# Cross-attention with grouped heads: five key tiles of each step added by transfers into neighbour tiles, attention's loops written out

## The chip, the cores and the metric

The kernel runs on one core of a Trainium2 chip. Its time is device microseconds (us) of one execution, from launch to the last result; the time of a kernel is the median of its runs. The core has five engines that run side by side and meet at semaphores: TensorE (PE, matrix products into PSUM), VectorE (DVE), ScalarE (ACT), GpSimd (POOL) and SyncE (SP, which issues most transfers), and 16 DMA engines.

## The reference

Cross-attention with grouped queries, all in float32: 4 batches, 1024 queries and 1601 keys of width 1024, 32 query heads of width 32 that share 8 key heads, 4 to each.

```
q = x @ Wq + bq;  k = ctx @ Wk + bk;  v = ctx @ Wv + bv
scores = einsum('bkgld,bksd->bkgls', q, k) / sqrt(32) + mask
attn   = softmax(scores, axis=-1)
out    = einsum('bkgls,bksd->bkgld', attn, v)
x1     = out @ Wo + bo + x
return layernorm(x1) * gamma + beta
```

The mask of this case is zero everywhere. The kernel looks at it once on the chip and takes, on TensorE, its unmasked list of work.

## The kernel before, in words

Three stages follow one another: the projections (to about 780 us), attention (`attend`, to about 3550 us) and the output projection with its norm (to the end). The change touches attention alone.

Attention is done in 64 steps. A step is one batch, one half of the queries (`LQ` = 512) and one key head, with its `G` = 4 query heads. Four steps are a quad (`QUAD`), and there are 16 quads. A step takes the 1601 keys in `ST` = 13 tiles of 128 (the last has 65). For each tile and each of the four heads TensorE makes a logit tile, keys on the partitions (letter `L`, 52 in a step). ScalarE writes its exponent into a quarter of the tile's `weights` buffer (128 x 4 x 512). When the four are there, TensorE multiplies the buffer with v into `mixed` (letter `M`, 13 in a step). The maxima that the softmax subtracts are found one step and more ahead, from score tiles (`S`, 32 in a step) that VectorE reduces; they are turned once a step (`T`) and brought by ScalarE, VectorE and a small transfer of SyncE into the next step's query tile.

The softmax also needs the sum of the weights over all keys. The 13 buffers of a step are first added up elementwise, and one group of products with ones (`P`, `denominators`) then sums over the partitions. That adding up is GpSimd's work, and is what is changed:

- Tiles 0, 1, 3, 4, 6, 7, 9, 10 and 12 (`POOL`) are added by eight additions on GpSimd into `sum_pool` (line 736).
- Tiles 5, 8 and 11 are added by transfers that accumulate (`accum_op=ALU.add`, 1 MB each, line 747) into the buffer of tile 2, the base; each waits for the one before it.
- A fourth such transfer, `merge` (line 754), adds the base to `sum_pool`. It is issued after the first addition of the next step, and `denominators` waits for it.

A `weights` buffer may be written again when its mix is done and its tile has been added. There are eight: two for the base, a ring of 4 for `POOL` and a ring of 2 for the others (`BASES`, `RINGS`). ScalarE waits for both at the first head of each tile (`exponents`).

The order of TensorE's work in a step is written out by hand in `ORDER`, and ScalarE follows the same string. Each engine runs its list in order:

```
ORDER = "LLLSLSLLSLMSLLSLMMSLLSLLSLSLLSLMMSLLSLLSLSLLSLMMSLLSLLSLSLLSLPMMLSLSLLLSLSTMMLLSLLSLSLLSLSLLSLMMSLS"
```

Its first `M` is tile 12 of the step before (`FIRST_MIX` = 1), so the later ones are tiles 0, 1; 2, 3; 4, 5; 6, 7 (just behind `P`); 8, 9 (behind `T`); 10, 11. ScalarE copies the finished `mixed` of a step once, early in the next step (line 1038).

On TensorE, ScalarE and VectorE the first and the last quad are written out and the fourteen between are a hardware loop, `Fori(1, NQUAD - 1)`. GpSimd loops over eight steps at a time, `Fori(1, NLQ - 1)`. SyncE loops over batches. It loads q, k and v three steps ahead: q and k when the last logit of the step is done, v when its last mix is.

At the very end `last_denominators` doesn't wait for all additions: the tiles from `LATE` = 10 on go to TensorE one by one.

Of the kernel before, what the change touches and what calls it, by code (L numbers as in the profile page):

```python
# [462 lines left out]
def attend(nc, mask_flat, q_dram, k_dram, v_dram, a_dram, d_dram, r_dram, wo_dram, ident, mask_size, qk_store, wo_spare, wo_in):  # L463
# [1 line left out]
    NQUAD = NSTEP // QUAD  # L465
    NROW = G * LQ // P
    LEAD = 6
    REST = (2, 5, 8, 11)
    POOL = tuple(st for st in range(ST) if st not in REST)
    RINGS = (4, 2)  # L470
    BASES = 2
    LATE = 10
    NPOOL = len(POOL) - 1

    ORDER = "LLLSLSLLSLMSLLSLMMSLLSLLSLSLLSLMMSLLSLLSLSLLSLMMSLLSLLSLSLLSLPMMLSLSLLLSLSTMMLLSLLSLSLLSLSLLSLMMSLS"
    FIRST_MIX = 1
# [25 lines left out]

    def ring(st):

        return (POOL, RINGS[0], BASES) if st in POOL else (REST[1:], RINGS[1], BASES + RINGS[0])

    def buffer(s, st):

        if st == REST[0]:
            return s % BASES  # L510
        tiles, size, first = ring(st)
        return first + (s * len(tiles) + tiles.index(st)) % size

    def tile_before(s, st):

        if st == REST[0]:
            return s - BASES, st
        tiles, size, _ = ring(st)
        n = s * len(tiles) + tiles.index(st) - size
        return n // len(tiles), tiles[n % len(tiles)]  # L520

    with ExitStack() as held:
        def sb(name, shape, dt=F32):
# [15 lines left out]
        weights = [sb(f"weights{i}", [P, G, LQ]) for i in range(BASES + sum(RINGS))]  # L539
# [31 lines left out]
        exp_done = sem("exp_done")  # L571
        pool_added = sem("pool_added")
        pool_seen = sem("pool_seen")
        rest_added = sem("rest_added")
        rest_merged = sem("rest_merged")
        mix_done = sem("mix_done")
        mixed_copied = sem("mixed_copied")
        denom_done = sem("denom_done")
# [138 lines left out]
        @block.gpsimd  # L717
        def _(pool):

            nc.gpsimd.memset(ones[:], 1.0).then_inc(const_done, 1)  # L720
            for i, k in enumerate(k_sb):
                pool.wait_ge(const_done, 1 + i)
                nc.gpsimd.memset(k[STACK:SHIFT, :].bitcast(F32), 1.0).then_inc(const_done, 1)

            def add(quad, s, n):

                step, st = quad * QUAD + s, POOL[n + 1]
                w = min(P, S - st * P)
                pool.wait_ge(exp_done, quad * (QUAD * ST * G) + (s * ST + st + 1) * G)
                if n == 0:  # L730
                    pool.wait_ge(denom_done, step + 1)
                    first = weights[buffer(s, POOL[0])]
                else:
                    pool.wait_ge(pool_added, step * NPOOL + n)
                    first = sum_pool[s % 2]
                nc.gpsimd.tensor_tensor(sum_pool[s % 2][0:w], first[0:w], weights[buffer(s, st)][0:w], ALU.add).then_inc(pool_added, 1)  # L736

            def add_rest(quad, s, k):

                step, st = quad * QUAD + s, REST[k]  # L740
                pool.wait_ge(exp_done, quad * (QUAD * ST * G) + (s * ST + st + 1) * G)
                if k == 1:
                    pool.wait_ge(mix_done, quad * (QUAD * ST) + (s * ST + REST[0] + 1 + MIX0))
                else:
                    pool.wait_ge(rest_added, step * (16 * (len(REST) - 1)) + 16 * (k - 1))
                pool.sem_inc(pool_seen, 1)
                pool.dma_start(weights[buffer(s, REST[0])][:], weights[buffer(s, st)][:], accum_op=ALU.add).then_inc(rest_added, 16)  # L747

            def merge(step, s):

                pool.wait_ge(pool_added, step * NPOOL + NPOOL)
                pool.wait_ge(rest_added, step * (16 * (len(REST) - 1)) + 16 * (len(REST) - 1))
                pool.sem_inc(pool_seen, 1)
                pool.dma_start(sum_pool[s % 2][:], weights[buffer(s % QUAD, REST[0])][:], accum_op=ALU.add).then_inc(rest_merged, 16)

            def sums(quad, s, first=False, last=False):
                for n in range(NPOOL):
                    if last and POOL[n + 1] >= LATE:
                        break
                    for k, st in enumerate(REST):  # L760
                        if k and POOL[n] < st < POOL[n + 1]:
                            add_rest(quad, s, k)
                    add(quad, s, n)
                    if n == 0 and not first:
                        merge(quad * QUAD + (s - 1), s - 1)
# [18 lines left out]
            def queries(a, first=False, final=False):  # L784
                with pool.If(any_mask > 0):
                    clamp_exp(a)
                for n in range(KVH):
                    if n >= KVH - 2 and not final:
                        with pool.If(any_mask > 0):
                            clamp_max(a + 1, range(0, 2) if n == KVH - 2 else range(2, NLT))  # L790
                    sums(a * (KVH // QUAD) + n // QUAD, n % QUAD, first and n == 0, final and n == KVH - 1)

            with pool.If(any_mask > 0):
                clamp_max(0, range(NLT))
            queries(0, first=True)
            with pool.Fori(1, NLQ - 1) as a:
                queries(a)
            queries(NLQ - 1, final=True)

        @block.tensor  # L800
        def _(pe):
# [87 lines left out]

            def denominators(step, s):  # L890

                pe.wait_ge(rest_merged, step * 16 + 16)
                sum_heads(logit[SUMS % BANKS], ones[:], sum_pool[s % 2], P, True, True).then_inc(denom_done, 1)

            def last_denominators():

                bank, s = logit[SUMS % BANKS], QUAD - 1
                pe.wait_ge(exp_done, NSTEP * ST * G)
                for st in range(LATE, ST):
                    w = min(P, S - st * P)  # L900
                    sum_heads(bank, ones[0:w, :], weights[buffer(s, st)], w, st == LATE, False)
                pe.wait_ge(rest_added, (NSTEP - 1) * (16 * (len(REST) - 1)) + 16 * sum(st < LATE for st in REST[1:]))
                sum_heads(bank, ones[:], weights[buffer(s, REST[0])], P, False, False)
                pe.wait_ge(pool_added, (NSTEP - 1) * NPOOL + sum(st < LATE for st in POOL[1:]))
# [27 lines left out]
            def steps(masked):  # L932
# [3 lines left out]
                    if m == NROW + 1:  # L936
                        turn(0, 0)
                quad_steps(0, masked, first=True)
                with pe.Fori(1, NQUAD - 1) as quad:
                    quad_steps(quad, masked)  # L940
                quad_steps(NQUAD - 1, masked, last=True)
                for tile in range(QUAD * ST - FIRST_MIX, QUAD * ST):
                    mix(NQUAD - 1, tile)
# [11 lines left out]
        def _(dve):  # L955
# [41 lines left out]
                if m == NROW + 3:  # L997
                    copy_lo(0)
            quad_steps(0, first=True)
            with dve.Fori(1, NQUAD - 1) as quad:  # L1000
                quad_steps(quad)
            quad_steps(NQUAD - 1, last=True)

# [1 line left out]
        def _(act):  # L1005
# [3 lines left out]
            def exponents(quad, s, u):  # L1009
# [2 lines left out]
                before, old = tile_before(s, st)  # L1012
                if h == 0 and not (isinstance(quad, int) and quad == 0 and before < 0):

                    if st == REST[0]:
                        act.wait_ge(rest_merged, quad * (16 * QUAD) + (16 * before + 16))
                    else:
                        act.wait_ge(mix_done, quad * (QUAD * ST) + (before * ST + old + 1 + MIX0))

                        if old in POOL:  # L1020
                            act.wait_ge(pool_added, quad * (QUAD * NPOOL) + (before * NPOOL + max(POOL.index(old), 1)))
                        else:
                            act.wait_ge(rest_added, quad * (QUAD * 16 * (len(REST) - 1)) + 16 * (before * (len(REST) - 1) + REST.index(old)))
# [37 lines left out]

            copy_hi(0, None, 0)
            quad_steps(0, first=True)
            with act.Fori(1, NQUAD - 1) as quad:
                quad_steps(quad)
            quad_steps(NQUAD - 1, last=True)
            copy_mixed(NQUAD - 1, QUAD - 1)
# [242 lines left out]
```

## Time and profile before

| | us |
|---|---|
| runs: lowest, median, highest | 3944.19, 3960.93, 3966.63 |
| the profiled execution's own time | 3947.47 |
| its span, first to last instruction | 3945.8 |
| TensorE products busy | 3808.5 (97%) |
| GpSimd busy | 2893.7 (73%) |
| VectorE busy | 2496.9 (63%) |
| ScalarE busy | 2036.8 (52%) |
| GpSimd's additions, line 736, chained | 446 at 4.74 |
| the accumulating transfers, lines 747 and 754 | 191 and 63, 1 MB each |
| mean granted TensorE clock | 0.969 |

The profile is of one execution. Busy time is the time in which an engine had an instruction under way; on TensorE the ends are modelled, so a share near 100% does not say that it runs at its peak. An idle time is put down to what ended it, "issue" where nothing that the profile shows did.

### The profile page before, as it was taken

Reading aid. Unit: us, or ns where it says so; the run is one execution under the profiler, and the core shown is the slowest. Engines: PE = TensorE matmul, PEld = TensorE weight load, DVE = VectorE, ACT = ScalarE, POOL = GpSimd, SP = SyncE. Lnnn points to the kernel's source line nnn. Section 1 sums busy time; section 2 is a strip of 40 time slices with the busy share of each in tenths; the row PEclk is TensorE's granted clock in tenths of the full one; section 3 lists DMA queues with packets and bytes.
Section 4 is the critical chain, followed back from the end, with each engine's and each line's share of the span. In section 5 each row is a group of like instructions: output and inputs, shape, how many; then the busy total and the mean of one; then the engine's idle time right before and its main releaser. Section 6 shows DMA issues by size and latency. Waiting matters only on the chain. (4 is left out here: it accounts for less than half of the span.)

```text
span 3945.8 us, 66424 instructions
## 1 busy us (share of the span) xinstructions
PE 3808.5 (97%) x20306; PEld 2404.1 (61%) x20306; DVE 2496.9 (63%) x2904; ACT 2036.8 (52%) x3854; POOL 2893.7 (73%) x1104
## 2 busy tenths in 40 slices
PE   8999999699999999999999999999999999997998
PEld 7998888455555555555555555555555555536887
DVE  3334445387767776777777667676766767735665
ACT  2222212136666666666666666666666666661110
POOL 1111111149999999999999999899989999994655
PEclk9999999879999999999999999999999999998999
DMA  5435555746766676666676676667667667667664
GB/s 178 144 133 184 201 202 202 242 92 140 153 149 135 142 158 136 147 144 142 143 156 145 136 155 136 136 141 155 141 136 155 136 147 154 147 142 224 183 195 128
DMA packets 294206, 613.22 MB, mean 155 GB/s; under 512 B 131696, under 2 KB 168688, under 8 KB 261360
## 3 DMA queue, kind: packets, MB, share of 16 engines
q0 software_dynamic: 58080, 337.15, 38.2%
q1 hardware_dynamic: 232528, 265.54, 24.7%
q10 hardware_dynamic: 3264, 6.29, 0.4%
q8 instruction: 184, 3.01, 0.3%
q14 instruction: 150, 1.23, 0.1%
HBM read 244.50 MB, written 96.99 MB: 87 GB/s over the span
## 5 line engine op out<-in xcount | busy, mean ns | idle before, releaser
L968 DVE TENSOR_REDUCE half_max<-score 128x1 f32<-128x800 f32 (+1 forms) x2048 | 1895.4, 985 | 789.3 <-PE score L821 787.3
L1026 ACT ACTIVATE weights<-logit 128x512 f32<-128x512 f32 (+1 forms) x3328 | 1736.0, 602 | 851.9 <-PE logit L866 825.6
L736 POOL TENSOR_TENSOR sum_pool<-sum_pool,weights 128x2048 f32<-128x2048 f32 x446 | 2114.5, 4741 | 41.3 <-ACT weights L1026 22.7
L821 PE MATMUL score<-qk_store 96*128 96x400 f32 (+1 forms) x4096 | 1227.2, 382 | 15.4 <-DMA qk_store<-k_parts 10.5
L866 PE MATMUL logit<-qk_store 98*128 98x512 f32 (+1 forms) x3328 | 1204.4, 420 | 37.8 <-issue 35.6
L821 PEld LDWEIGHTS score<-qk_store 96*128 96x128 f32 x4096 | 702.4, 194 | 580.4 <-DVE half_max L968 401.3
L876 PE MATMUL mixed<-weights,v_sb 128*32 128x512 f32 x6656 | 823.2, 609 | 0.7 <-ACT weights L1026 0.7
L866 PEld LDWEIGHTS logit<-qk_store 98*128 98x128 f32 (+1 forms) x3328 | 618.2, 188 | 279.0 <-issue 149.7
L876 PEld LDWEIGHTS mixed<-weights,v_sb 128*32 128x32 f32 x6656 | 178.5, 110 | 401.4 <-ACT weights L1026 223.2
L736 POOL TENSOR_TENSOR sum_pool<-weights 128x2048 f32<-128x2048 f32 x64 | 303.9, 4749 | 108.3 <-ACT weights L1026 103.7
L450 POOL DMA_DIRECT2D q_parts<-o_hi x64 | 34.6, 540 | 302.5 <-DMA q_parts<-o_lo 147.8
L1188 PE MATMUL acc<-qk_store,a_hi 128*128 128x512 f32 x576 | 186.8, 396 | 25.8 <-DVE a_lo L1223 25.8
L347 ACT ACTIVATE o_hi<-summed,bq_scaled 128x512 fp32r<-128x512 f32 x64 | 44.1, 688 | 301.5 <-PE summed L259 274.4
L325 ACT CAST t_hi<-turned 128x512 fp32r<-128x512 f32 x168 | 95.3, 583 | 141.3 <-PE turned L254 141.2
L747 POOL DMA_DIRECT2D weights<-weights x191 | 165.9, 868 | 1.1 <-DMA weights<-weights 1.1
L407 DVE TENSOR_SCALAR full<-summed,bq_scaled 128x512 f32<-128x512 f32 x64 | 48.1, 751 | 185.9 <-ACT o_hi L347 185.9
L1277 POOL TENSOR_TENSOR total<-total,beta_row 128x1024 f32<-128x1024 f32 x32 | 100.4, 3137 | 76.0 <-DVE total L1244 76.0
L1270 POOL TENSOR_TENSOR total<-total,bo_row 128x1024 f32<-128x1024 f32 x32 | 90.2, 2826 | 85.5 <-DMA total<-in_x 85.3
L456 POOL DMA_DIRECT2D v_rows<-v_store x52 | 28.0, 539 | 159.9 <-DMA v_rows<-v_store 111.3
L1188 PEld LDWEIGHTS acc<-qk_store,a_hi 128*128 128x128 f32 x576 | 109.2, 190 | 53.2 <-issue 26.7
L372 DVE TENSOR_TENSOR t_lo<-turned,t_hi 128x512 fp32r<-128x512 f32 x168 | 113.0, 685 | 43.3 <-ACT t_hi L325 43.0
L259 PE MATMUL summed<-t_hi,wq_hi 128*128 128x512 f32 x512 | 134.6, 404 | 0.0
(87 smaller groups left out, 2766.0 us busy)
## 6 DMA issues: line engine op xcount, KB each, us to landing
weights<-weights POOLq DMA_DIRECT2D x191, 1024.0 KB, 7.6
sum_pool<-weights POOLq DMA_DIRECT2D x63, 1024.0 KB, 7.5
qk_store<-q_parts SPq DMA_DIRECT2D x192, 256.0 KB, 4.1
qk_store<-k_parts SPq DMA_DIRECT2D x192, 200.1 KB, 6.8
rows<-in_ctx SPq DMA_DIRECT2D x26, 1024.0 KB, 5.2
landing<-in_mask_Bx1xSxS_ff SPq DMA_DIRECT2D x32, 800.5 KB, 5.4
rows<-in_x SPq DMA_DIRECT2D x16, 1024.0 KB, 5.3
q_parts<-o_hi POOLq DMA_DIRECT2D x64, 256.0 KB, 2.6
```

The costliest lines, as they stand in the source:

```text
L259: last = nc.tensor.matmul(acc, lhs, rhs, start=(n == 0), stop=(n == len(pairs) - 1))
L325: nc.scalar.copy(t_hi[par][:, t, :], turned[t % 2][:]).then_inc(hi_done, 1)
L372: nc.vector.tensor_tensor(t_lo[par][:, t, :], turned[t % 2][:], t_hi[par][:, t, :].bitcast(F32), ALU.subtract).then_inc(lo_done, 1)
L736: nc.gpsimd.tensor_tensor(sum_pool[s % 2][0:w], first[0:w], weights[buffer(s, st)][0:w], ALU.add).then_inc(pool_added, 1)
L747: pool.dma_start(weights[buffer(s, REST[0])][:], weights[buffer(s, st)][:], accum_op=ALU.add).then_inc(rest_added, 16)
L821: last = nc.tensor.matmul(score[j][:, c, 0:w], q_sb[buf][0:STACK, h, lt * P:(lt + 1) * P], k_sb[buf][0:STACK, start:start + w], start=True ...
L866: last = nc.tensor.matmul(bank[0:w, :], k_sb[s][:, keys], q_sb[s][:, h, :], start=True, stop=not masked, skip_group_check=masked)
L876: last = nc.tensor.matmul(out[h * HD:(h + 1) * HD, :], lhs, rhs[0:w, h, :], start=start, stop=stop)
L968: nc.vector.tensor_reduce(half_max[m // NROW % 2][:, k % G, k // G, j:j + 1], score[j][:, :, 0:HALVES[j][2]], mybir.AxisListType.XY, ALU.m ...
L1026: nc.scalar.activation(weights[buffer(s, st)][0:w, h, :], logit[u % BANKS][0:w, :], ACT.Exp).then_inc(exp_done, 1)
L1188: last = nc.tensor.matmul(acc[j * NT + t][:, n, :], a[:, k, cols], w[k][:, out_cols], start=(k == 0 and m == 0), stop=(k == KVH - 1 and m ...
L1277: nc.gpsimd.tensor_tensor(total[r][:], total[r][:], beta_row[:], ALU.add).then_inc(final, 1)
```

## The change

The 13 tiles are split anew. Five pairs (`PAIRS`) are made: tile 1 is added into the buffer of tile 0, 4 into 3, 7 into 6, 9 into 8 and 11 into 10, each by one accumulating transfer issued by GpSimd (`accumulate`). It waits until the second tile's exponents are done and the first tile's mix is done. The transfers no longer wait for one another. Tiles 2, 5 and 12 stay plain. GpSimd then makes seven additions over 0, 2, 5, 3, 6, 8, 12 and 10 in this order (`ADDED`); one that takes a pair's buffer waits for its transfer. Base and `merge` are gone, and `denominators` waits for the seventh addition. The eight `weights` buffers become three rings: 4 for the tiles that take (`TAKES`), 2 for those that give (`GIVES`), 2 for the plain ones. `last_denominators` takes tiles 10, 11, 12, the buffer of tile 8 (with 9) and `sum_pool`.

The hardware loops of attention are written out on ScalarE, VectorE and GpSimd, and on TensorE for the unmasked list; SyncE's loop and TensorE's masked one stay.

```diff
-    REST = (2, 5, 8, 11)
-    POOL = tuple(st for st in range(ST) if st not in REST)
-    RINGS = (4, 2)
-    BASES = 2
+    PAIRS = ((0, 1), (3, 4), (6, 7), (8, 9), (10, 11))
+    TAKES = tuple(p for p, _ in PAIRS)
+    GIVES = tuple(r for _, r in PAIRS)
+    PLAIN = tuple(st for st in range(ST) if st not in TAKES + GIVES)
+    ADDED = (0, 2, 5, 3, 6, 8, 12, 10)
+    NP = len(PAIRS)
+    NPOOL = len(ADDED) - 1
+    RINGS = (4, 2, 2)
...
+            def accumulate(quad, s, i):
+
+                p, r = PAIRS[i]
+                pool.wait_ge(exp_done, quad * (QUAD * ST * G) + (s * ST + r + 1) * G)
+                pool.wait_ge(mix_done, quad * (QUAD * ST) + (s * ST + p + 1 + MIX0))
+                pool.sem_inc(pool_seen, 1)
+                pool.dma_start(weights[buffer(s, p)][:], weights[buffer(s, r)][:], accum_op=ALU.add).then_inc(pair_sem(s, i), 16)
...
             def add(quad, s, n):
-                step, st = quad * QUAD + s, POOL[n + 1]
+                step, st = quad * QUAD + s, ADDED[n + 1]
                 w = min(P, S - st * P)
-                pool.wait_ge(exp_done, quad * (QUAD * ST * G) + (s * ST + st + 1) * G)
                 if n == 0:
                     pool.wait_ge(denom_done, step + 1)
-                    first = weights[buffer(s, POOL[0])]
+                    pool.wait_ge(pair_sem(s, 0), pair_count(quad, s, 0))
+                    first = weights[buffer(s, ADDED[0])]
                 else:
                     pool.wait_ge(pool_added, step * NPOOL + n)
                     first = sum_pool[s % 2]
+                if st in TAKES:
+                    i = TAKES.index(st)
+                    pool.wait_ge(pair_sem(s, i), pair_count(quad, s, i))
+                else:
+                    pool.wait_ge(exp_done, quad * (QUAD * ST * G) + (s * ST + st + 1) * G)
                 nc.gpsimd.tensor_tensor(sum_pool[s % 2][0:w], first[0:w], weights[buffer(s, st)][0:w], ALU.add).then_inc(pool_added, 1)
...
+            def sums(quad, s, last=False):
+                accumulate(quad, s, 0)
+                accumulate(quad, s, 1)
+                add(quad, s, 0)
+                add(quad, s, 1)
+                accumulate(quad, s, 2)
+                add(quad, s, 2)
+                accumulate(quad, s, 3)
+                add(quad, s, 3)
+                if not last:
+                    accumulate(quad, s, 4)
+                    add(quad, s, 4)
+                    add(quad, s, 5)
+                    add(quad, s, 6)
...
             def denominators(step, s):
-                pe.wait_ge(rest_merged, step * 16 + 16)
+                pe.wait_ge(pool_added, step * NPOOL + NPOOL)
...
                 quad_steps(0, masked, first=True)
-                with pe.Fori(1, NQUAD - 1) as quad:
-                    quad_steps(quad, masked)
+                if masked:
+                    with pe.Fori(1, NQUAD - 1) as quad:
+                        quad_steps(quad, masked)
+                else:
+                    for quad in range(1, NQUAD - 1):
+                        quad_steps(quad, masked)
...
                 if h == 0 and not (isinstance(quad, int) and quad == 0 and before < 0):
...
+                    act.wait_ge(mix_done, quad * (QUAD * ST) + (before * ST + old + 1 + MIX0))
+                    if old in GIVES:
+                        i = GIVES.index(old)
+                        act.wait_ge(pair_sem(before, i), pair_count(quad, before, i))
                     else:
+                        act.wait_ge(pool_added, quad * (QUAD * NPOOL) + (before * NPOOL + added(old)))
...
-            with dve.Fori(1, NQUAD - 1) as quad:
+            for quad in range(1, NQUAD - 1):
                 quad_steps(quad)
...
-            with act.Fori(1, NQUAD - 1) as quad:
+            for quad in range(1, NQUAD - 1):
                 quad_steps(quad)
```

## Rows read from the trace of the kernel before

**Rows 1.** The page's slices: busy tenths of TensorE and GpSimd in 40 slices.

```profile
PE   8999999699999999999999999999999999997998
POOL 1111111149999999999999999899989999994655
```

**Rows 2.** Windows: busy us (instructions) of each engine, granted clock, DMA share, GB/s.

```profile
840.00:1160.00 320.00, 319.76 (x1776) 176.31 (x1774) 233.09 (x267) 220.13 (x428) 308.46 (x93) 1.00 0.66 141
1160.00:1185.00 25.00, 22.96 (x93) 12.93 (x93) 13.36 (x15) 12.66 (x25) 18.25 (x7) 0.73 0.75 162
1185.00:1330.00 145.00, 144.86 (x809) 79.75 (x811) 105.72 (x123) 100.38 (x196) 139.60 (x42) 1.00 0.67 140
```

**Rows 3.** Timeline of ScalarE, line 1038: start, duration, operation, idle before and releaser.

```profile
875.86 0.59 ACT L1038 COPY mixed_sb<-mixed 128x512 f32<-128x512 f32 x1 [0.27 <-PE mixed L876]
...
1040.80 0.58 ACT L1038 COPY mixed_sb<-mixed 128x512 f32<-128x512 f32 x1 [0.40 <-PE mixed L876]
...
1123.07 0.59 ACT L1038 COPY mixed_sb<-mixed 128x512 f32<-128x512 f32 x1 [0.35 <-PE mixed L876]
...
1169.38 0.58 ACT L1038 COPY mixed_sb<-mixed 128x512 f32<-128x512 f32 x1 [1.30 <-PE mixed L876]
...
3263.30 0.58 ACT L1038 COPY mixed_sb<-mixed 128x512 f32<-128x512 f32 x1 [0.41 <-PE mixed L876]
...
3427.91 0.59 ACT L1038 COPY mixed_sb<-mixed 128x512 f32<-128x512 f32 x1 [0.27 <-PE mixed L876]
```

**Rows 4.** Timeline of TensorE: first, longest and last idle time at a quad's start.

```profile
1162.08 1.65 PE L866 MATMUL logit<-qk_store 98*128 98x512 f32 x3 [2.04 <-issue]
...
1505.69 1.64 PE L866 MATMUL logit<-qk_store 98*128 98x512 f32 x3 [4.28 <-issue]
...
3216.46 1.35 PE L866 MATMUL logit<-qk_store 98*128 98x512 f32 x3 [1.83 <-issue]
```

**Rows 5.** Waits, 840 to 1160 us: waiter, releaser, us in total, times, longest.

```profile
ACT weights L1026 <- PE logit L866: 90.8, 60, 2.1
...
POOL sum_pool L754 <- DMA weights<-weights: 5.7, 5, 1.5
ACT weights L1026 <- POOL sum_pool L736: 4.0, 2, 2.0
```

**Rows 6.** Timeline of ScalarE in one straight step.

```profile
953.82 4.28 ACT L1026 ACTIVATE weights<-logit 65x512 f32<-65x512 f32 x8 [1.91 <-PE logit L866]
...
968.80 4.20 ACT L1026 ACTIVATE weights<-logit 128x512 f32<-128x512 f32 x8 [1.99 <-PE logit L866]
974.97 4.19 ACT L1026 ACTIVATE weights<-logit 128x512 f32<-128x512 f32 x8 [1.98 <-PE logit L866]
...
987.11 4.11 ACT L1026 ACTIVATE weights<-logit 128x512 f32<-128x512 f32 x8 [2.00 <-PE logit L866]
```

**Rows 7.** Timeline of TensorE in the same step: two of its mixes.

```profile
979.27 1.04 PE L876 MATMUL mixed<-weights,v_sb 128*32 128x512 f32 x8
...
992.30 1.92 PE L876 MATMUL mixed<-weights,v_sb 128*32 128x512 f32 x16
```

**Rows 8.** Timeline of SyncE's queue and of GpSimd in the same step.

```profile
953.87 1.28 SPq L603 DMA_DIRECT2D qk_store<-q_parts  x3
...
967.53 0.88 POOL L754 DMA_DIRECT2D sum_pool<-weights  x1 [1.54 <-DMA weights<-weights]
968.13 9.65 POOL L736 TENSOR_TENSOR sum_pool<-sum_pool,weights 128x2048 f32<-128x2048 f32 x2
```

**Rows 9.** Landing: line 747 whole run, line 754, line 747 in 950 to 962.

```profile
DMA to landing us min/median/max: 6.9/7.6/13.0
...
DMA to landing us min/median/max: 6.9/7.5/9.2
...
DMA to landing us min/median/max: 11.0/11.0/11.0
```

**Rows 10.** DMA queues, 840 to 1160 us: packets, MB, share of the 16 engines.

```profile
q0 software_dynamic: 4318, 31.45, 48.5%
```

More of the change, by code:

```diff
@@ L467, in attend @@
     LEAD = 6
-    REST = (2, 5, 8, 11)
-    POOL = tuple(st for st in range(ST) if st not in REST)
-    RINGS = (4, 2)
-    BASES = 2
+    PAIRS = ((0, 1), (3, 4), (6, 7), (8, 9), (10, 11))
[6 more added lines that the diff above has]
+    RINGS = (4, 2, 2)
     LATE = 10
-    NPOOL = len(POOL) - 1
     ORDER = "LLLSLSLLSLMSLLSLMMSLLSLLSLSLLSLMMSLLSLLSLSLLSLMMSLLSLLSLSLLSLPMMLSLSLLLSLSTMMLLSLLSLSLLSLSLLSLMMSLS"
@@ L503, in ring @@
     def ring(st):
-        return (POOL, RINGS[0], BASES) if st in POOL else (REST[1:], RINGS[1], BASES + RINGS[0])
+        for tiles, size, first in ((TAKES, RINGS[0], 0), (GIVES, RINGS[1], RINGS[0]), (PLAIN, RINGS[2], RINGS[0] + RINGS[1])):
+            if st in tiles:
+                return tiles, size, first
     def buffer(s, st):
-        if st == REST[0]:
-            return s % BASES
         tiles, size, first = ring(st)
@@ L514, in tile_before @@
     def tile_before(s, st):
-        if st == REST[0]:
-            return s - BASES, st
         tiles, size, _ = ring(st)
@@ L520, in tile_before, with added, pair_sem, pair_count @@
         return n // len(tiles), tiles[n % len(tiles)]
+    def added(st):
+        return max(ADDED.index(st), 1)
+    def pair_sem(s, i):
+        return pair_added[(s * NP + i) % 2]
+    def pair_count(quad, s, i):
+        return quad * (QUAD * NP // 2 * 16) + 16 * ((s * NP + i) // 2 + 1)
     with ExitStack() as held:
@@ L538, in attend @@
         parts_t = sb("parts_t", [NROW, 2, P], F32R)
-        weights = [sb(f"weights{i}", [P, G, LQ]) for i in range(BASES + sum(RINGS))]
+        weights = [sb(f"weights{i}", [P, G, LQ]) for i in range(sum(RINGS))]
         sum_pool = [sb(f"sum_pool{i}", [P, G, LQ]) for i in range(2)]
@@ L573, in attend @@
         pool_seen = sem("pool_seen")
-        rest_added = sem("rest_added")
-        rest_merged = sem("rest_merged")
+        pair_added = [sem(f"pair_added{i}") for i in range(2)]
         mix_done = sem("mix_done")
@@ L735, in add @@
                     first = sum_pool[s % 2]
-                nc.gpsimd.tensor_tensor(sum_pool[s % 2][0:w], first[0:w], weights[buffer(s, st)][0:w], ALU.add).then_inc(pool_added, 1)
[L738 to L765, printed above, removed]
+                if st in TAKES:
[3 more added lines that the diff above has]
+                    pool.wait_ge(exp_done, quad * (QUAD * ST * G) + (s * ST + st + 1) * G)
@@ L782, in clamp_exp, with queries @@
                 nc.gpsimd.tensor_scalar(mask_exp[:], mask_exp[:], -FAR, None, ALU.max).then_inc(mask_exp_ready, KVH // QUAD)
-            def queries(a, first=False, final=False):
+            def queries(a, final=False):
                 with pool.If(any_mask > 0):
@@ L790, in queries @@
                             clamp_max(a + 1, range(0, 2) if n == KVH - 2 else range(2, NLT))
-                    sums(a * (KVH // QUAD) + n // QUAD, n % QUAD, first and n == 0, final and n == KVH - 1)
+                    sums(a * (KVH // QUAD) + n // QUAD, n % QUAD, final and n == KVH - 1)
             with pool.If(any_mask > 0):
                 clamp_max(0, range(NLT))
-            queries(0, first=True)
-            with pool.Fori(1, NLQ - 1) as a:
+            queries(0)
+            for a in range(1, NLQ - 1):
                 queries(a)
@@ L901, in last_denominators @@
                     sum_heads(bank, ones[0:w, :], weights[buffer(s, st)], w, st == LATE, False)
-                pe.wait_ge(rest_added, (NSTEP - 1) * (16 * (len(REST) - 1)) + 16 * sum(st < LATE for st in REST[1:]))
-                sum_heads(bank, ones[:], weights[buffer(s, REST[0])], P, False, False)
-                pe.wait_ge(pool_added, (NSTEP - 1) * NPOOL + sum(st < LATE for st in POOL[1:]))
+                pe.wait_ge(pair_sem(s, 3), pair_count(NQUAD - 1, s, 3))
+                sum_heads(bank, ones[:], weights[buffer(s, TAKES[3])], P, False, False)
+                pe.wait_ge(pool_added, (NSTEP - 1) * NPOOL + 4)
                 sum_heads(bank, ones[:], sum_pool[s % 2], P, False, True).then_inc(denom_done, 1)
@@ L1013, in exponents @@
                 if h == 0 and not (isinstance(quad, int) and quad == 0 and before < 0):
-                    if st == REST[0]:
-                        act.wait_ge(rest_merged, quad * (16 * QUAD) + (16 * before + 16))
-                    else:
[L1018 to L1023, printed above, removed]
+                    act.wait_ge(mix_done, quad * (QUAD * ST) + (before * ST + old + 1 + MIX0))
+                    if old in GIVES:
+                        i = GIVES.index(old)
+                        act.wait_ge(pair_sem(before, i), pair_count(quad, before, i))
+                    else:
+                        act.wait_ge(pool_added, quad * (QUAD * NPOOL) + (before * NPOOL + added(old)))
                 act.wait_ge(logit_done, quad * (QUAD * ST * G) + ((s * ST + st) * G + h + 1 + LOGITS0))
```

## The prediction

> **What bounds the kernel now.** I read the slices first, then windows, the chain, the step starts and the waits. The slices [rows 1] show attention as the long middle in which TensorE and GpSimd both stand at 9 tenths or more: either could be the bound, and slices can't tell which. The chain of waits lies in the output stage and says nothing of attention, so I went to windows [rows 2]. From 840 to 1160 us TensorE is busy 319.76 of 320 us at clock 1.00; from 1160 to 1185 the clock is 0.73, that is, part of the time at 1.2 instead of 2.4 GHz, and TensorE is idle 2 us of 25; then all is full again. ScalarE's copy of the finished mix, once a step, gives the period [rows 3]: 875.86 to 1040.80 is 164.94 for the first four steps, 41.24 each; 3263.30 to 3427.91 is 164.61, 41.15 each; but 1123.07 to 1169.38 is 46.31. Those slow steps recur once in four, at the branch back of TensorE's loop over quads (`Fori(1, NQUAD - 1)`, 14 turns, 13 branches). There TensorE begins with an idle time of 1.83 to 4.28 us put down to "issue": it waits for nothing that the profile shows [rows 4], with thirteen such rows in all. Going into the loop (1040) and out of it (after 3263) no step is long: those quads run in straight line.
>
> Inside straight code the period is TensorE's order of work with VectorE's and ScalarE's answers woven in. ScalarE waits for logits 90.8 us of 320, for GpSimd at most 4.0, and GpSimd itself waits 5.7 for the last rest transfer before the merge [rows 5]. So GpSimd is busy nearly all the time and still not what sets the step.
>
> **The change part by part.** Durations are of the profiled execution: span 3945.8, its own time 3947.47, 1.7 around the span. The median of the runs shown is 3960.93, 13.5 above it, with 3944.19 and 3966.63 at the ends.
>
> *Loops written out (TensorE unmasked, ScalarE, VectorE, GpSimd).* The 13 quads with a branch behind them last from 1040.80 to 3263.30, 2222.5 us for 52 steps. In straight line they would take 52 × 41.15 = 2139.8 or 52 × 41.24 = 2144.5. Saving 82.7 or 78.0; I take 80.5. About 35 of it are the idle times at the branches (13 at a mean of 2.7); the rest is the slow clock behind them and the engines falling out of step. ScalarE's and VectorE's branches lie in the same moment and are gone too. Bounds: if only the idle times went, 35; if straight code stalled as much as the loop did, 0. SyncE keeps its loop over batches, one branch back after sixteen steps, with loads three steps ahead: nothing.
>
> The Trainium skill ("Runtime: NRT & Kernel Launch", Instruction fetch mechanics) says that prefetch is sequential and that a taken branch outside the fetched pages waits for a fetch. The trace cannot show a fetch as the cause of "issue", but its place agrees; by the rule the sum is the same 80.5.
>
> *Eight additions become seven, no merge, five pair transfers instead of three and a merge.* GpSimd's additions take 4.8 us each in the chain (9.65 for two) and a DMA issue moves the next addition by 0.6 (967.53 to 968.13) [rows 8]. Before: 8 × 4.8 + 4 × 0.6 = 40.8 a step; after: 7 × 4.8 + 5 × 0.6 = 36.6. The 4.2 us are worth nothing in the sum, as GpSimd doesn't set the step; what counts is whether the new waits are met. I lay one step out from its first exponent, 954.35 (second of the eight from 953.82), as zero [rows 6, 7, 8]:
> - Pair (3,4) needs exponent 4, +15.5 (second of the group at 968.80). Issue +15.6, add tile 2 to +21.1, tile 5 to +25.9.
> - Pair (6,7) needs the mix of tile 6: the first of the two from 979.27, +26.0. Then tile 3 to +31.5, pair (8,9) issued.
> - Tile 6 needs pair (6,7) landed, 26.05 + 7.5 = +33.6; added by +38.5.
> - Pair (10,11) needs the mix of tile 10, half of 992.30's row, +39.0. Then tiles 8, 12 and 10: 0.6 + 3 × 4.85 gives +54.2, which is +13.0 of the next step, whose pair (0,1) is issued there.
>
> Landing takes 6.9 to 13.0 us, median 7.6, for the rest transfers, and 6.9 to 9.2, median 7.5, for the merge, which starts at +13.2 and is the nearest row for pair (0,1) [rows 9]. Deadlines: ScalarE's tile 7 starts at +21.7 (third of the group at 974.97) and writes the buffer that pair (0,1) read: landed +20.5, 1.2 to spare. Tile 11 at +34.9 (fifth of 987.11's) needs pair (6,7), +33.6: 1.3 to spare. Tile 9 at +28.4 has three; tiles 1 and 4 of the next step five. The denominators, just ahead of the mix at 979.27, need all seven additions by +24 and have them by +13 (before, the merge landed at about +20.7).
>
> The first deadline closes a cycle that does not slacken when the step is late: tile 7, 17.35 us to the mix of tile 10, 0.6, three additions 14.55, landing 7.5, together 40.1 against a step of 41.15. Its other path has the pair (10,11) itself: 17.35, its landing, one addition 4.85, and 7.5. That transfer is issued 1.5 us ahead of the next step's q and k loads, which go out at +40.7 (953.87 is 0.5 before zero). The transfer that now meets them took 11.0 [rows 9]. With 10.5: 40.3; with 11.0: 40.7; with 12: 41.8; with 13.0: 42.7. So it is mostly hidden and sometimes not. Bounds: 0 a step, or 42.7 - 41.15 = 1.6 a step (97 us over 61 steps). I take 0.2, near the low end since 11.0 still fits: 12 us.
>
> DMA traffic: the accumulating queue holds the 16 engines 48.5% of 840 to 1160, with 30 transfers there [rows 10], 155 us or 5.2 each; five a step are 26 of 41.15 or 63%. All queues together had 0.66 there [rows 2], so the others 17.5%: 80% in all. It fits, but pairs (0,1) and (3,4) are issued 2.6 us apart, so the second lands near +25, before tile 9's +28.4. Loads and the shift's small transfer come later by a few us; q and k are three steps ahead, and the shift goes out before tile 10 for a use after tile 12.
>
> A price for a transfer stands in the Trainium skill ("DMA: Bandwidth & Descriptors", Anatomy of one DMA): 2.0 us plus the bytes at 436 GB/s, 4.4 us for one of these. The trace disagrees, with no accumulate under 6.9; by the page's figure the 12 us would be 0.
>
> *The tail.* The last step's sums end with tile 6 at +38.5 and pair (8,9) at +39, both before the last exponents at +41: unchanged within 2 us. Projections and output are untouched.
>
> **Sum.** 3947.5 - 80.5 + 12 = 3879. Against the median it would be 3892, against the profiled execution 3879; the branch stalls vary from 1.8 to 4.3 us and are the likeliest source of the spread between runs, so I stay near the lower: 3880.
>
> **The rivals.**
> *A, slower: transfers in flight together delay one another.* Before, no two accumulates overlap. If pair (3,4), issued 2.6 us behind (0,1), took half the engines from it, the 5.2 us of (0,1) would be stretched by 2.5 to 5 and land at 10 to 12.4 us. The cycle is then 32.6 + 10 to 12.4 = 42.6 to 45.0 a step, 1.5 to 3.9 over, 90 to 240 us in all; minus 80.5: 3957 to 4105, middle 4030. It decides from a landing of about 9.9, where the loss eats the saving. For it: the tight deadline. Against it: both are on one queue, and 1.2 us are there to spare.
> The Trainium skill (same page, Queues, rings and completion order) has descriptors of one ring started in order and turns taken only between queues; by that rule A doesn't happen and 3880 stands.
> *B, the cycle binds partly.* The pair (10,11) lands at 12 to 13 behind the q and k loads: 0.6 to 1.6 a step, 37 to 97 us: 3904 to 3964.
> *C, the stalls are not the branches'.* Then straight code has them too: 3947.5, plus 12: 3960. Against: the straight passages at 1040 and after 3263, which have none.
> *D, the relief shortens the step.* If the 4.0 us that ScalarE waited for GpSimd in 320 do hold the step, it is 0.5 us shorter, twice that if the waits hide others of TensorE: 31 to 61 us less, 3849 to 3819 (taking the 12 along). Against: both waits are 2 us, the length of ScalarE's ordinary wait for TensorE behind a pair of mixes.
>
> **How the numbers follow.** Forecast (3850 to 3904): 0.60. B: 0.17. A: 0.11. C: 0.06. D: 0.06. A measurement tells about 0.5%, 20 us, from no change: faster is below 3941. Forecast, D and three quarters of B are faster: 0.79. Same takes the rest of B, C and a little of A: 0.11; slower 0.10. The range: 3848 leaves out D, 3955 leaves out A, C's upper half and B's end, some 0.18.
>
> **What would show it.** Right: periods of ScalarE's copy of the mix without a long one in four; no idle of TensorE over 1 us by "issue" between 880 and 3540; clock 1.00 throughout; period 41.1 to 41.6; GpSimd idle some 4 us a step, on transfers and mixes. Wrong: ScalarE waiting at tile 7 or 11 for a weights transfer (A, B); landings of pair (0,1) over 9; idle times of 2 to 4 us every four steps (C); a period under 41.0 (D).

## The result, and the profile after

The changed kernel takes 4102.92 us (4102.43 to 4105.23, 4 runs) beside 3952.56 for the kernel before (3937.52 to 3966.63, 4 runs): ratio 1.038, interval [1.034, 1.043]. It is 150 us slower. I had forecast 3880 in a range of 3848 to 3955 and given 0.10 to slower.

The slices of the page after show TensorE as in [rows 1] and GpSimd lower. PEclk is TensorE's granted clock in tenths; its mean is 0.953, against 0.969 before:

```profile
PE   8999999699999999999999999999999999997998
POOL 1111111168888787888888877878888788783654
PEclk9999999689999999999999999999999999998999
```

GpSimd has less to do and is idle more, and still the kernel is slower. The slices are too coarse to show TensorE's loss; windows do (959 us busy against 981, clock 0.96 against 0.98). Windows of the changed kernel over 1000 us of attention (columns as in [rows 2]), and the same for the kernel before:

```profile
1500.00:2500.00 1000.00, 959.48 (x5118) 520.20 (x5117) 673.84 (x765) 634.01 (x1229) 810.56 (x269) 0.96 0.81 161
```

```profile
1500.00:2500.00 1000.00, 981.34 (x5355) 542.06 (x5351) 702.52 (x800) 664.87 (x1285) 936.60 (x281) 0.98 0.68 145
```

ScalarE's copies of the mix, the counterpart of [rows 3]:

```profile
877.31 0.59 ACT L1050 COPY mixed_sb<-mixed 128x512 f32<-128x512 f32 x1 [0.25 <-PE mixed L887]
...
3575.74 0.59 ACT L1050 COPY mixed_sb<-mixed 128x512 f32<-128x512 f32 x1 [0.27 <-PE mixed L887]
```

Sixty steps in 2698.4 us are 44.97 each, against 41.15 in straight code before. They vary between 41.7 and 47.6, and there is no longer one long step in four: the branch stalls of [rows 4] are gone. In their place stands a wait in every step. Waits of the changed kernel, 860 to 3680 us (waiter, releaser, us, times, longest):

```profile
ACT weights L1038 <- PE logit L877: 813.3, 516, 3.8
...
POOL sum_pool L761 <- issue: 165.2, 48, 4.1
ACT weights L1038 <- DMA weights<-weights: 154.5, 62, 4.0
POOL weights L743 <- ACT weights L1038: 142.7, 62, 3.0
PE logit L877 <- ACT weights L1038: 124.0, 69, 3.5
...
POOL sum_pool L761 <- DMA weights<-weights: 97.5, 69, 3.4
POOL weights L743 <- PE mixed L887: 66.2, 44, 1.9
```

ScalarE waits for a pair transfer 62 times, once a step; TensorE then waits for ScalarE. Counted over the whole run, the wait stands at the first head of tile 11 in 63 of the 64 steps and at no other tile. Where it happens is to be seen in the timeline of one step. First GpSimd (start, duration, line, operation, count, idle before and releaser):

```profile
2002.34 0.85 POOL L743 DMA_DIRECT2D weights<-weights  x1
2005.03 0.86 POOL L743 DMA_DIRECT2D weights<-weights  x1 [1.84 <-ACT weights L1038]
2009.60 4.59 POOL L761 TENSOR_TENSOR sum_pool<-weights 128x2048 f32<-128x2048 f32 x1 [3.71 <-issue]
2014.26 4.58 POOL L761 TENSOR_TENSOR sum_pool<-sum_pool,weights 128x2048 f32<-128x2048 f32 x1
2018.78 0.87 POOL L743 DMA_DIRECT2D weights<-weights  x1
2019.39 4.88 POOL L761 TENSOR_TENSOR sum_pool<-sum_pool,weights 128x2048 f32<-128x2048 f32 x1
2023.92 1.18 POOL L743 DMA_DIRECT2D weights<-weights  x1
2026.88 4.54 POOL L761 TENSOR_TENSOR sum_pool<-sum_pool,weights 128x2048 f32<-128x2048 f32 x1 [1.77 <-DMA weights<-weights]
2033.34 0.87 POOL L743 DMA_DIRECT2D weights<-weights  x1 [1.92 <-PE mixed L887]
2033.94 14.25 POOL L761 TENSOR_TENSOR sum_pool<-sum_pool,weights 128x2048 f32<-128x2048 f32 x3
2048.14 0.87 POOL L743 DMA_DIRECT2D weights<-weights  x1
```

The same step on ScalarE, and then on TensorE:

```profile
2021.65 2.06 ACT L1038 ACTIVATE weights<-logit 128x512 f32<-128x512 f32 x4 [2.00 <-PE logit L877]
2026.81 2.08 ACT L1038 ACTIVATE weights<-logit 128x512 f32<-128x512 f32 x4 [3.09 <-DMA weights<-weights]
```

```profile
2027.45 0.80 PE L877 MATMUL logit<-qk_store 98*128 98x512 f32 x1 [2.56 <-ACT weights L1038]
2030.80 3.59 PE L887 MATMUL mixed<-weights,v_sb 128*32 128x512 f32 x16
```

The window around that last row (columns as in [rows 2]):

```profile
2030.00:2035.00 5.00, 5.00 (x22) 1.34 (x21) 1.01 (x2) 1.13 (x3) 3.08 (x3) 0.58 0.27 54
```

Read it in a round. The first row issues pair (0,1). The first addition takes the buffer of tile 0 and so starts only at 2009.60, 7.26 later, when that transfer has landed. The profile calls this wait "issue", as it found no releaser, but the transfer issued at 2002.34 landed 7.1 later, at 2009.4. Two additions put the issue of pair (6,7) at 2018.78, 9.18 later. It frees the buffer for tile 11, whose exponents start at 2026.81, 8.03 later. TensorE waits 2.56 for them, and its next pair of mixes takes 3.59 instead of the 1.92 of [rows 7]: behind the idle time the granted clock is 0.58 in the window above, that is, mostly 1.2 GHz. The first of these mixes (tile 10) lets pair (10,11) go at 2033.34, 6.53 later; three additions more, 14.80, and pair (0,1) of the next step goes at 2048.14. Together 45.80 us, and in this step no link of the round has slack. The same five links, averaged over the steps 2 to 60, are 7.5, 9.2, 7.7, 5.8 and 14.8 us, 44.95 together, which is the period of 44.97. The fourth is 6.1 on average in the 48 of these steps in which TensorE's clock is low within it, and 4.6 in the other 11.

### The profile page after: what moved, and what is told of

Its sections match the earlier page's. It is cut to its first block and busy times, and to the rows that moved or that the text cites. A ratio compares the mean times of both kernels' runs of the same rounds, so it can differ in the third digit from the quotient of the medians.

```text
span 4100.9 us, 55400 instructions
## 1 busy us (share of the span) xinstructions
PE 3878.5 (95%) x20306; PEld 2421.8 (59%) x20306; DVE 2511.4 (61%) x2904; ACT 2036.2 (50%) x3854; POOL 2645.5 (65%) x1104
## 5 line engine op out<-in xcount | busy, mean ns | idle before, releaser
L761 POOL TENSOR_TENSOR sum_pool<-sum_pool,weights 128x2048 f32<-128x2048 f32 x381 | 1779.4, 4670 | 107.7 <-DMA weights<-weights 92.5
L877 PE MATMUL logit<-qk_store 98*128 98x512 f32 (+1 forms) x3328 | 1244.3, 431 | 127.8 <-ACT weights L1038 127.5
L832 PEld LDWEIGHTS score<-qk_store 96*128 96x128 f32 x4096 | 717.8, 196 | 540.4 <-DVE half_max L983 300.1
L887 PE MATMUL mixed<-weights,v_sb 128*32 128x512 f32 x6656 | 862.9, 635 | 0.7 <-ACT weights L1038 0.7
L743 POOL DMA_DIRECT2D weights<-weights x319 | 296.9, 932 | 288.0 <-ACT weights L1038 150.7
L761 POOL TENSOR_TENSOR sum_pool<-weights 128x2048 f32<-128x2048 f32 x64 | 293.8, 4590 | 218.7 <-issue 165.2
L1200 PE MATMUL acc<-wo_late,a_hi 128*128 128x512 f32 x384 | 130.3, 393 | 0.0
```

What stands on the lines that cost most here:

```text
L743: pool.dma_start(weights[buffer(s, p)][:], weights[buffer(s, r)][:], accum_op=ALU.add).then_inc(pair_sem(s, i), 16)
L832: last = nc.tensor.matmul(score[j][:, c, 0:w], q_sb[buf][0:STACK, h, lt * P:(lt + 1) * P], k_sb[buf][0:STACK, start:start + w], start=True ...
L877: last = nc.tensor.matmul(bank[0:w, :], k_sb[s][:, keys], q_sb[s][:, h, :], start=True, stop=not masked, skip_group_check=masked)
L887: last = nc.tensor.matmul(out[h * HD:(h + 1) * HD, :], lhs, rhs[0:w, h, :], start=start, stop=stop)
L1200: last = nc.tensor.matmul(acc[j * NT + t][:, n, :], a[:, k, cols], w[k][:, out_cols], start=(k == 0 and m == 0), stop=(k == KVH - 1 and m ...
```

## The experiments

**Theory 1**: the change closed the round just read; the loops were priced rightly. **Rival 2**: five transfers a step, at 80% of the DMA engines, slow everything. The first four kernels ran on one chip beside 3949.93 us for the kernel before (3942.28 to 3962.74, 7 runs).

### e1_flat: the loops alone

VectorE's and GpSimd's loops, cut from the diff here, are written out in the same way as ScalarE's.

```diff
 the kernel before
-                with pe.Fori(1, NQUAD - 1) as quad:
-                    quad_steps(quad, masked)
+                if masked:
+                    with pe.Fori(1, NQUAD - 1) as quad:
+                        quad_steps(quad, masked)
+                else:
+                    for quad in range(1, NQUAD - 1):
+                        quad_steps(quad, masked)
...
-            with act.Fori(1, NQUAD - 1) as quad:
+            for quad in range(1, NQUAD - 1):
...
```

> The kernel before with only its four attention loops written out (TensorE unmasked, ScalarE, VectorE, GpSimd); base, three rest transfers and merge stay. Theory 1 (the branch stalls were priced rightly, the loss is all in the pair scheme): no step over 42 us in the copies of the mix, clock 1.00 through attention, 3952.6 - 80.5 = 3872 us. Rival (straight code stalls too, or the loop's branch wasn't the cause): 3950 us.

Measured: 3873.06 us (3869.0 to 3873.46), ratio 0.980 [0.978, 0.982]. Every step takes 41.2 to 41.3 (one 41.54) until the last two. Two copies of the mix, four steps apart, and the window of the same stretch:

```profile
2691.82 0.59 ACT L1042 COPY mixed_sb<-mixed 128x512 f32<-128x512 f32 x1 [0.25 <-PE mixed L876]
...
2856.85 0.59 ACT L1042 COPY mixed_sb<-mixed 128x512 f32<-128x512 f32 x1 [0.27 <-PE mixed L876]
```

```profile
1500.00:2500.00 1000.00, 999.34 (x5553) 550.82 (x5556) 728.98 (x832) 688.73 (x1336) 972.30 (x292) 1.00 0.71 149
```

The clock is 1.00. The loops were worth 76.9 us; the pair scheme then costs 4102.9 - 3873.1 = 230. This kernel is the fastest of all that ran.

### e2_pairs_looped: the pair scheme alone

The change with its four hardware loops put back.

> The changed kernel with the hardware loops put back: the pair scheme alone. Theory 1 (first addition waits for pair (0,1), so pair (6,7) goes out 4 us late and ScalarE waits for it before tile 11; the cycle runs through GpSimd and its transfers, not through the start of the step): TensorE's stall at a branch falls largely into slack of the cycle, so 4103 to 4130 us. Rival (costs simply add: the pair scheme costs 230 and the branches 80 whatever stands beside them): 4183 us.

Measured: 4191.4 us (4182.48 to 4198.47), ratio 1.060 [1.058, 1.063]. My expectation missed: the stalls are not absorbed, the costs add up (4103 + 88). At a quad's start ScalarE now idles 5.1 to 7.5 us by "issue", in twelve of the places, and TensorE waits for it; the step there takes 47 to 57 us. The round is 3.7 us a step longer than TensorE's 41.24, less than such a stall. In e10 below ScalarE's branch idles only 2.2 to 2.6 us; what makes it longer here, the other loops or the pair transfers, was not tested.

### e3_plain_first: the first addition without a transfer

```diff
 the changed kernel
-    ADDED = (0, 2, 5, 3, 6, 8, 12, 10)
+    ADDED = (2, 5, 0, 3, 6, 8, 12, 10)
...
                     pool.wait_ge(denom_done, step + 1)
-                    pool.wait_ge(pair_sem(s, 0), pair_count(quad, s, 0))
                     first = weights[buffer(s, ADDED[0])]
```

> The changed kernel with the order of the additions 2, 5, 0, 3, 6, 8, 12, 10: the first one takes two plain tiles and waits for no transfer; same five transfers, same rings, seven additions. Theory 1: cycle is 7.3 (landing of pair (0,1)) + 4.6 (one addition instead of two) + 8.0 (landing of pair (6,7)) + 6.3 (tile 11 to the mix of tile 10) + 0.6 + 14.0 (three additions) = 40.8 a step, just under 41.15: 3872 to 3900 us, with ScalarE's wait for transfers near zero. Rival 2 (five transfers at 80% of the DMA engines are what slows the step, whatever the order): above 4050 us.

Measured: 3883.54 us (3878.6 to 3884.99), ratio 0.983 [0.981, 0.985], 219 less than the changed kernel. Waits, 860 to 3480 us:

```profile
POOL sum_pool L760 <- DMA weights<-weights: 77.9, 84, 1.6
...
ACT weights L1037 <- DMA weights<-weights: 6.2, 7, 1.6
```

ScalarE's 154.5 us for transfers are down to 6.2. The DMA share rises to 0.88:

```profile
1500.00:2500.00 1000.00, 998.04 (x5535) 548.76 (x5531) 725.13 (x827) 684.95 (x1328) 878.67 (x290) 1.00 0.88 174
```

The same five transfers, faster steps, more load on the DMA engines: rival 2 falls. Giving GpSimd an addition that needs no transfer while pair (0,1) is on its way was worth 219 of the 230 us.

### e4_first_pair_early: pair (0,1) issued one addition earlier

```diff
 the changed kernel
-            def sums(quad, s, last=False):
-                accumulate(quad, s, 0)
+            def sums(quad, s, first=False, last=False):
+                if first:
+                    accumulate(quad, s, 0)
...
                     add(quad, s, 5)
+                    accumulate(quad + (s + 1) // QUAD, (s + 1) % QUAD, 0)
                     add(quad, s, 6)
```

> The changed kernel with the transfer of pair (0,1) issued one addition earlier, ahead of the last addition of the step before; everything else, the order of additions too, as in the change. Theory 1: it is issued near +8 and has landed by +16, so that the first addition starts at once behind pair (3,4); the cycle is open and the step is TensorE's 41.15: 3870 to 3885 us. Rival 2 (DMA load): above 4050 us. Rival 3 (the waits for mixes, new in the change, hold GpSimd, not the landing): these stay, so above 4000 us.

Measured: 4008.18 us (4006.56 to 4014.6), ratio 1.015 [1.012, 1.017]. Better than the change by 95, and far from 3870. The transfer goes out earlier and lands hardly earlier: counted from the step's first exponent it is issued at +8.6 and landed at +19.6, against +13.0 and +20.1 in the changed kernel (medians). Landing of pair (0,1) issued at 1749.70 here, and of the one issued at 1736.16 in the changed kernel:

```profile
DMA to landing us min/median/max: 11.7/11.7/11.7
```

```profile
DMA to landing us min/median/max: 7.0/7.0/7.0
```

Over eleven steps from 1500 on it took 10.3 to 12.0 here, 7.0 to 7.9 there; the medians of the run are 11.3 and 7.05. Early in the step it meets the next q, k and v loads. Whether that is the cause, the light-load kernels below ask. Rival 3 (the waits for mixes) had also forecast over 4000; e6 settles that too, as it keeps these waits.

### e5_third_pair_early: pair (6,7) issued one addition earlier

These three ran beside 3955.8 us for the kernel before (3946.25 to 3969.77, 7 runs).

```diff
 the changed kernel
                 add(quad, s, 0)
-                add(quad, s, 1)
                 accumulate(quad, s, 2)
+                add(quad, s, 1)
                 add(quad, s, 2)
```

> The changed kernel with the transfer of pair (6,7) issued ahead of the second addition instead of behind it; the first addition still waits for pair (0,1). Theory 1 (the length of the cycle decides): ScalarE no longer waits for pair (6,7), whose issue is now bound by the mix of tile 6, but GpSimd's own round remains: landing of pair (0,1) 7.0, seven additions of 4.65, three issues of 0.6 = 41.4 to 41.7 a step against TensorE's 41.24. So 3873 + 62 x 0.3 = 3885 to 3910 us. Rival (the first addition's wait alone is what costs, whatever stands behind it): about the changed kernel's 4103 us.

Measured: 4211.65 us (4203.48 to 4218.72), ratio 1.064 [1.061, 1.067]: slower by 109 than the change it was to mend, 300 off my expectation, and not the rival's 4103 either. Timeline of GpSimd, then ScalarE:

```profile
2014.74 1.75 POOL L743 DMA_DIRECT2D weights<-weights  x2
2021.85 4.56 POOL L761 TENSOR_TENSOR sum_pool<-weights 128x2048 f32<-128x2048 f32 x1 [5.36 <-issue]
2028.00 0.88 POOL L743 DMA_DIRECT2D weights<-weights  x1 [1.59 <-PE mixed L887]
...
2045.76 13.93 POOL L761 TENSOR_TENSOR sum_pool<-sum_pool,weights 128x2048 f32<-128x2048 f32 x3 [1.33 <-DMA weights<-weights]
2059.63 1.78 POOL L743 DMA_DIRECT2D weights<-weights  x2
```

```profile
2021.79 3.05 ACT L1038 ACTIVATE weights<-logit 128x512 f32<-128x512 f32 x6 [2.43 <-DMA weights<-weights]
```

I had left out the other deadline. GpSimd is late, so pair (0,1) goes out late and tile 7's exponents wait for it (2.43). The mix of tile 6 stands behind tile 7's logits in TensorE's order, and pair (6,7) waits for that mix with all the additions queued behind it. In the change a whole addition filled that time. The round through tile 7 is 44.89 (2014.74 to 2059.63) in this step, another one than before and no shorter; where GpSimd's waits fall decides, not only how many. It is not the only one: the mean step is 46.6. Over the run ScalarE waits 186 us for pair (0,1) at tile 7, and also 75 at tile 1, for pair (8,9), and 74 at tile 4, for pair (10,11), where the changed kernel has no wait; at tile 11 it no longer waits. Pair (10,11) is issued 5.1 behind (8,9) here and lands in 12.4 (median; 8.6 in the changed kernel). How much each of the three waits costs was not taken apart.

### e6_early_light and e7_after_light: the loads of q, k and v taken away

In both, from the second batch on, the loads of q and k bring one row of 32, that of v one key tile of twelve, so these kernels leave out most of the data of batches 2 to 4.

```diff
+                    w = HD if isinstance(b, int) and b == 0 else 1
-                    sp.dma_start(q_sb[j][r * HD:(r + 1) * HD].bitcast(F32), src).then_inc(qk_in[j], 16)
+                    sp.dma_start(q_sb[j][r * HD:r * HD + w].bitcast(F32), src[0:w]).then_inc(qk_in[j], 16)
...
```

> The kernel with pair (0,1) issued one addition earlier, but from the second batch on the loads of q, k and v fetch one row of 32 (v: one key tile of twelve), so the attention of batches 2 to 4 is not computed from its own data; all semaphores, instructions and waits stay. Theory (pair (0,1), issued near +8, lands in 11 us because the loads of the next q, k and v are in flight): it lands in about 7 here, the steps of batches 2 to 4 take 41.2 us, those of batch 1 43.5 as before: 4008 - 48 x 2.4 = 3893 us. Rival (it is late behind pair (10,11) on the same queue, or for another reason): 3980 to 4010 us.

> The changed kernel with the same light loads of q, k and v from the second batch on (attention of batches 2 to 4 not from its own data). Theory 1 (the cycle is made of additions and of landings that don't meet these loads: 7.0 for pair (0,1), 8.0 for pair (6,7)): steps of batches 2 to 4 are 0 to 1 us shorter, 4050 to 4103 us. Rival 2 (the load on the DMA engines is what slows the changed kernel): steps near 41.3, about 3930 us.

Measured, one run each: 3896.66 us for the light e4, 4090.44 us for the light change. Copies of the mix in the light e4:

```profile
1394.67 0.59 ACT L1054 COPY mixed_sb<-mixed 128x512 f32<-128x512 f32 x1 [0.25 <-PE mixed L891]
...
3374.56 0.59 ACT L1054 COPY mixed_sb<-mixed 128x512 f32<-128x512 f32 x1 [0.27 <-PE mixed L891]
```

Those 48 steps take 41.25 each; the twelve before them, with full loads, 43.0. Pair (0,1) lands in 6.9 to 7.8 (three looked at, 2430 to 2513; median of the run 7.0). So its lateness in e4 was the loads. The light change gains 12 us only: its round hardly meets these loads, which is rival 2's end a second time.

### e8_looped_light: the branches with and without the loads

e2 with the same light loads. This kernel and the two below ran beside 3953.35 us (3945.72 to 3960.71, 4 runs).

> The changed kernel with its hardware loops put back and the light loads of q, k and v from the second batch on (attention of batches 2 to 4 not from its own data). Theory (an engine behind its branch waits for instructions that come over the same DMA engines, and the loads that go out at the same moment delay them): ScalarE's idle time by issue at the quad's start falls from 5 to 7.5 us to under 4, and the boundary step from 55 to about 50 us. Rival (the branch costs what it costs): the idle times stay between 5 and 7.5 us.

Measured, one run: 4192.4 us, as e2. ScalarE's waits by "issue" are 61.0 us in 11 places from 1040 to 3200, longest 6.8; the boundary steps 52 to 56 us. Over all thirteen places they are 3.4 to 6.8, somewhat below e2's, but the time is the same. The rival holds: q, k and v loads are not what makes a branch cost what it does. Whether the pair transfers do was not tested.

### e9_only_tensor_loop and e10_only_scalar_loop: whose branch it is

The kernel before, all attention loops written out but one.

> The kernel before with all attention loops written out but TensorE's. If TensorE's own branch makes the idle time of 2.7 us and the slow clock behind it: 3950 us, as before. If the stall is ScalarE's or VectorE's, which TensorE only shows: 3875 us.

> The kernel before with all attention loops written out but ScalarE's. If TensorE's own branch makes the idle time: 3875 us, ScalarE's branch being hidden in its waits for logits. If ScalarE's branch is as long and shows by itself: 3900 to 3950 us.

Measured: 3988.59 us (3984.05 to 3995.08, 3 runs), ratio 1.010 [1.007, 1.013], with TensorE's loop alone; 3921.59 us (3919.46 and 3923.72), ratio 0.991 [0.988, 0.995], with ScalarE's alone. Waits in the first, 1040 to 3300 us:

```profile
PE logit L866 <- issue: 40.2, 13, 3.6
```

Over e1's 3873 (on another chip, where the kernel before took 3.4 us less) TensorE's branch costs 116 us, 8.9 for each of 13 branches, of which its idle time is 3.1; ScalarE's costs 49, 3.7 each. All four loops together, the kernel before, cost 77. So TensorE's own branch does make the stall, ScalarE's isn't hidden either, and together they cost less than TensorE's alone, for which my 3950 missed by 39.

The granted clocks say where most of that lies. What is missing to a clock of 1.00 over the span is, as an estimate, 147 us in e9 (0.963 over 3982), 122 in the kernel before (0.969 over 3946) and 66 in e1 (0.983 over 3871). TensorE's loop alone thus loses some 25 us more to the slow clock than all four together, and 5 more in idle time (40.2 against 35.6). Why its clock is low for longer stays open.

## Why the prediction was wrong

**The loops** were right: 80.5 forecast, 76.9 measured, thirteen boundary steps at a time, clock and all (e1). On the choice of the starting point nothing is decided: 3947.5 - 80.5 is 3867, the median less 80.5 is 3880, and e1's 3873 lies midway. Its runs spread by 4.5 us instead of 20, those of the looped e2 by 16; but e5, without loops, spread by 15, so branches are not the only source.

**What bounds the kernel** was right: TensorE's order sets 41.2, and four microseconds less work on GpSimd are worth nothing (e1 beside e3: steps of 41.24 and 41.25).

**The step that failed** is the second one of the layout: "Pair (3,4) needs exponent 4, +15.5 (second of the group at 968.80). Issue +15.6, add tile 2 to +21.1". The first addition takes tile 0's buffer as well as tile 2's, and waits for pair (0,1), in the diff's own words. My text has that transfer land at +20.5 one paragraph further down and never lays it against the addition that needs it. With it the first addition starts at +20.5, 4.3 late; pair (6,7) goes at +30 instead of +26 and lands at +38, while tile 11 is due at +34.9. The cycle I then drew, tile 7 through pair (10,11), 40.1 (its terms add up to 40.0), was a real one and not the longest. The longest, walked the same way with the rows at hand, is 7.5 + 2 x 4.8 + 7.6 + 4.1 (tile 11 at +34.9 to the mix of tile 10 at +39.0) + 0.6 + 3 x 4.85, near 44, 2.8 over TensorE's 41.15. The trace has 44.97 on average. Most of the rest is the fourth link, 5.8 instead of 4.1: TensorE's clock is low behind its wait for ScalarE, and there stands the mix that the round needs. In TensorE's own time the 230 us are made up of 124 of waiting for ScalarE and some 127 of slow clock, an estimate from the granted clocks (0.953 over 4101 us against e1's 0.983 over 3871); the two overlap in part. GpSimd's share alone, 7.0 of landing and seven additions and three issues (4.65 and 0.6 each), 41.4, was already over TensorE's step, so there was nothing with which to catch up.

**The 12 us** for the pairs look right where the failed step is mended, as e3 is 10.5 over e1, but that is luck. They were 0.2 us in every step for pair (10,11) meeting the loads, and e3's steps are otherwise as e1's. Of the difference 4.9 us lie in three single steps (44.26, 42.03 and 42.33) in which pair (0,1) landed late for tile 7, the deadline with 1.2 to spare, and 4.8 in the last two steps, where I had put "unchanged within 2 us". Pair (10,11) took 8.2 to 9.7 in the changed kernel, where I had feared 10.5 to 13; with light loads (e7) its median is 7.6 instead of 8.6, so being issued just ahead of the loads it loses about 1 us to them.

**Rival A** gave a number (3957 to 4105) that holds the result and a mechanism that doesn't. Pair (0,1) landed in a median of 7.05 (7.0 to 9.2) with pair (3,4) two to four microseconds behind it; it was the second that took longer, 8.3 to 11.3. In e5, where the second goes out 0.6 behind, the first still lands in 7.0 and the second in 11.5 (medians). The Trainium skill ("DMA: Bandwidth & Descriptors", Queues, rings and completion order) says that a DMA engine consumes one ring's descriptors in order. The trace agrees: on one queue the first is not robbed. My sign for A and B, ScalarE waiting at tile 11 for a transfer, did come, yet pair (6,7) was late because it was issued late; it landed in 7.4 (median). **Rival B**'s transfer was on time (8.2 to 9.7, not 12 to 13). **C** falls with e1. **D** falls: no step of e1 or e3 is under 41.1 before the last few.

**The Trainium skill's price** for a transfer (same page, Anatomy of one DMA), 4.4 us, is again contradicted: no accumulate of the changed kernel landed under 6.9.

## What to carry to other kernels

When work moves from one engine to transfers, list for each instruction every operand's producer, the first addition's two operands among them, and walk each closed round through the engines once; the longest round is the step, and a busy share or a count of additions says nothing of it. An addition that needs no transfer belongs between the issue of a transfer and the addition that needs it: reordering the first entries of one list was worth 219 us. Even so e3 is no faster than e1: work taken off an engine that doesn't set the step buys nothing, and its new waits can cost. Write out the loop of the engine that sets the pace if its branch shows as an idle time by "issue" with a slow clock behind it.

## What the runs showed of the hardware that I had not expected

- An accumulating transfer of 1 MB within the core's memory lands in a median of 7.05 us with nothing on its queue ahead of it, in 9.4 (8.3 to 11.3) with another one issued 1.8 to 3.9 us before it (pairs (0,1) and (3,4) of the changed kernel), and in 11.5 when the other is 0.6 before it (e5). Among the loads of q, k and v it took 11.3 in the median with the one ahead of it already landed (e4), and 7.0 when those loads are cut (e6).
- A hardware loop's branch on TensorE cost 8.9 us each time, of which 3.1 is idle (e9). The rest comes behind it, where the clock is lower; by the granted clocks of e9 and e1 the slow clock took some 6 a branch, as an estimate.
- In the changed kernel TensorE's wait of 2.56 us in mid step was followed by a granted clock of 0.58 from 2030 to 2035 and 16 products in 3.59 us instead of 1.92.
